# Filter loads of four groups moved into the edge stage, and three regroupings in a quantised feed-forward: a ViT block on one core

### What is the reference?

```python
h = edge_sum(gray(x))                      # x (16,3,256,256): two 3x3 Scharr maps, |a| + |b|, halved
u = layernorm(layernorm(h)) * gamma + beta
h = h + causal_conv(u, K) + D * u          # K (256 positions, 256 channels) from 64 complex modes, by FFT
v = act_quant(layernorm(h))                # round(v * 127 / rowmax), per token
g = silu(v @ ternary(w_gate).T); p = g * (v @ ternary(w_up).T)      # 256 -> 1024
out = h + act_quant(p) @ ternary(w_down).T                          # 1024 -> 256
```

### Which lines change?

The filter taps are split and written to HBM two units earlier in the edge loop (filter_largest and filter_parts at k = 11 and 12; state_weights goes to k = 14). The loads of groups 0 to 3 are issued ahead of the loads of the up and down weights; their slots lie in other parts of the tile toe, and the clearing of the slots is reordered. In the feed-forward the inverse roots of tiles 16 to 31 are computed in four calls of 4 tiles, the result scales in pairs of tiles after the pair's quantising, tile 30 is turned two places earlier, and some row maxima are taken over four tiles in one instruction.

```diff
-    CLEAR_AT = {6: 0, 8: 1, 10: 5}
+    CLEAR_AT = {6: 2, 8: 3, 10: 5}
+    GT = 8
+    ROOTS_AT = {9: 2 * GT, 11: 5 * GT // 2, 17: 3 * GT, 19: 7 * GT // 2}
+    TURN_AT = {1: 30, 3: 31}
-    LARGEST_IN = ({3: (0, 1), 4: (1, 2), 5: (2, 4)}, {1: (0, 1), 2: (1, 2), 3: (2, 3), 4: (3, 4)})
-    SCALES_IN = (5, 4)
+    LARGEST_IN = ({3: ((0, 2),), 4: ((2, 2),), 5: ((4, 4),)}, {3: ((0, 4),), 5: ((4, 4),)})
+    SCALES_IN = (5, 5)
-        slot32 = [toe[:, i * BLOCKS:(i + 1) * BLOCKS] for i in range(TS - 1)] + [gray_b[:, :]]
+        slot32 = [toe[:, i * BLOCKS:(i + 1) * BLOCKS] for i in (2, 3, 1, 0, 4)] + [gray_b[:, :]]
@@ sync
-            for i in range(3):
-                load_weights(i)
+            load_weights(0)
             sp.wait_ge(s_kpair, 1)
             sp.dma_start(filters..., kpair...).then_inc(s_kd, 16)
             sp.wait_ge(s_kd, 16)
+            for i in range(2):
+                load_toeplitz(i)
             sp.wait_ge(s_seamd, 16)
-            for i in range(TS):
+            load_toeplitz(2)
+            sp.wait_ge(s_powT, 1)
+            load_toeplitz(3)
+            for i in range(1, 3):
+                load_weights(i)
+            for i in range(4, TS):
                 load_toeplitz(i)
@@ gpsimd
-            clear(2)
-            clear(3)
+            clear(0)
+            clear(1)
...
                     pool.wait_ge(s_glo, NU)
+                    pool.wait_ge(s_powT, 1)
                     clear(CLEAR_AT[i])
...
             for n in range(NT + 1):
+                if n == NT - 1:
+                    quantize(n - 1)
                 if n > LAG + 1 and n % 2:
                     add_down(n - LAG - 2)
...
-                if n == 9:
-                    deviations(slice(2 * GT, NT))
+                if n in ROOTS_AT:
+                    deviations(slice(ROOTS_AT[n], ROOTS_AT[n] + GT // 2))
                 if r < NT // GT - 1 and c == 6:
                     group_scales(r + 1)
-                if n == NT - 1:
-                    quantize(n - 1)
-                if n and n % 4 == 0 and n < NT:
-                    down_scales(n - 4, 4)
-                if n in (NT - 2, NT):
+                if n >= 2 and n % 2 == 0:
+                    if n < NT:
+                        quantize(n - 2)
+                        quantize(n - 1)
                     down_scales(n - 2, 2)
-                if n >= 2 and n % 2 == 0 and n < NT:
-                    quantize(n - 2)
-                    quantize(n - 1)
@@ tensor
             def powers_transposed():
                 pe.wait_ge(s_pow, 1)
-                pe.wait_ge(s_kmax, 1)
+                pe.wait_ge(s_kpair, 1)
...
             def largest_tap():
-                pe.wait_ge(s_sw, 1)
+                pe.wait_ge(s_kmax, 1)
...
                 if k == 10:
+                    largest_tap()
+                if k == 11:
+                    largest_spread()
+                if k == 13:
                     powers_transposed()
-                if k == 11:
-                    largest_tap()
-                if k == 13:
-                    largest_spread()
...
             for c in range(LAG):
-                if c >= LAG - TURN - 1 and c < LAG - 1:
-                    turn(NT - LAG + c + 1)
+                if c in TURN_AT:
+                    turn(TURN_AT[c])
                 step(NT // GT, c, False)
@@ vector
                 if k == 11:
+                    filter_largest()
+                if k == 12:
+                    filter_parts()
+                if k == 14:
                     state_weights()
-                if k == 12:
-                    filter_largest()
...
-                if k == 14:
-                    filter_parts()
...
-            def largest(r, i):
+            def largest(r, i, count):
-                dve.wait_ge(s_cen, GT * r + i + 2 - FIRST)
+                dve.wait_ge(s_cen, GT * r + i + count - FIRST)
...
-                V.tensor_reduce(fam[:, i:i + 2], cen_slots(r, i, 2), ...).then_inc(s_fam, 1)
+                V.tensor_reduce(fam[:, i:i + count], cen_slots(r, i, count), ...).then_inc(s_fam, count // 2)
```

More of the change, by code:

```diff
@@ L69, in build_vit_block @@
     NT = B * S2
-    GT = 8
     LAG = 5
@@ L1693, in stats @@
                 tail_stats(GT // 2 * r + i).then_inc(s_fst, 1)
-            def largest(r, i):
-                dve.wait_ge(s_cen, GT * r + i + 2 - FIRST)
+            def largest(r, i, count):
+                dve.wait_ge(s_cen, GT * r + i + count - FIRST)
                 if r >= 1:
                     dve.wait_ge(s_gsc, 3 * r)
-                V.tensor_reduce(fam[:, i:i + 2], cen_slots(r, i, 2), axis=AX.X, op=ALU.max, apply_absolute_value=True).then_inc(s_fam, 1)
+                V.tensor_reduce(fam[:, i:i + count], cen_slots(r, i, count), axis=AX.X, op=ALU.max, apply_absolute_value=True)\
+                    .then_inc(s_fam, count // 2)
             def token_scales_of(tiles, cols, s_xsc):
@@ L1750, in pieces @@
                     for i in range(FIRST, GT, 2):
-                        largest(0, i)
+                        largest(0, i, 2)
                         yield
@@ L1759, in pieces @@
                 if r < NT // GT - 1:
-                    for i in range(*LARGEST_IN[min(r, 1)].get(c, (0, 0))):
-                        largest(r + 1, 2 * i)
+                    for i, count in LARGEST_IN[min(r, 1)].get(c, ()):
+                        largest(r + 1, i, count)
                         yield
```

### Where does the old version spend its time?

One profiled execution on the slowest core, in us unless ns is written; L12 is line 12 of the kernel. 1 busy time (PEld: TensorE's weight loads), 2 busy tenths in 40 slices (PEclk: granted clock), 3 DMA queues, 4 the chain that ended last, 5 costly groups with the idle time before them and its releaser, 6 DMA issues. The chain is left out here.

```text
span 266.2 us, 5484 instructions
## 1 busy us (share of the span) xinstructions
PE 228.4 (86%) x1862; PEld 135.8 (51%) x1862; DVE 222.3 (83%) x379; ACT 181.7 (68%) x310; POOL 194.8 (73%) x302
## 2 busy tenths in 40 slices
PE   0499999999983899799999659598888999999975
PEld 0144544544431666487787423255555665566654
DVE  3888787997979929376589998999998899999993
ACT  5454446469999686349991349949785896877733
POOL 8547789589999799999940066867898566976682
PEclk9999999999998999799999967999999999999999
DMA  6899977480769999999999000333439755557564
GB/s 197 258 317 281 289 229 241 129 270 2 260 181 221 219 219 219 219 191 221 174 234 146 0 2 0 62 67 72 99 83 156 166 131 118 118 131 167 133 155 165
DMA packets 78122, 43.55 MB, mean 164 GB/s; under 512 B 42509, under 2 KB 77709, under 8 KB 78095
## 3 DMA queue, kind: packets, MB, share of 16 engines
q1 hardware_dynamic: 78088, 43.22, 71.5%
q10 hardware_dynamic: 10, 0.03, 0.0%
HBM read 29.31 MB, written 4.49 MB: 127 GB/s over the span
## 5 line engine op out<-in xcount | busy, mean ns | idle before, releaser
L1158 PE MATMUL psum<-mixed,bparts 128*128 128x512 f16 x288 | 66.1, 390 | 10.2 <-POOL mixed L685 10.2
L1158 PEld LDWEIGHTS psum<-mixed,bparts 128*128 128x128 f16 x288 | 28.4, 99 | 45.6 <-POOL mixed L685 10.2
L836 POOL TENSOR_SCALAR toe<-toe,ptm 128x1024 f16<-128x1024 f32 x31 | 34.8, 1123 | 8.5 <-DVE ptm L1791 4.1
L1775 DVE TENSOR_TENSOR toe<-psum,raw 128x1024 f32<-128x1024 f32 x30 | 36.7, 1222 | 3.7 <-ACT raw L1089 2.4
L1089 ACT ACTIVATE raw<-psum,gsc 128x1024 f32<-128x1024 f32 x32 | 35.8, 1117 | 1.8 <-PE psum L1321 1.7
L1779 DVE TENSOR_REDUCE ptm<-toe 128x1 f32<-128x1024 f32 x30 | 36.4, 1214 | 0.6
L1321 PE MATMUL psum<-wgT,mixed 128*128 128x512 bf16 x128 | 34.5, 394 | 2.8 <-ACT raw L1089 2.8
L1321 PE MATMUL psum<-wuT,mixed 128*128 128x512 bf16 x128 | 33.7, 387 | 0.0
L1344 PE MATMUL psum<-wdT,toe 128*128 128x256 f16 x256 | 33.1, 273 | 0.0
L1662 DVE SCALAR_TENSOR_TENSOR h<-psum,ksc,h 128x512 f32<-128x512 f32 (+2 forms) x17 | 18.5, 1091 | 16.7 <-PE psum L1270 11.9
L761 POOL TENSOR_TENSOR h<-h,bias 128x512 f32<-128x512 f32 x16 | 31.7, 2021 | 0.1
(11 more groups left out here) (216 smaller groups left out, 496.8 us busy)
## 6 DMA issues: line engine op xcount, KB each, us to landing
img<-in_x_dram SPq DMA_DIRECT2D x16, 768.0 KB, 6.8
toe<-filters SPq DMA_DIRECT2D x14, 512.0 KB, 9.7
out_dram<-h SPq DMA_DIRECT2D x32, 128.0 KB, 2.0
toe<-filters SPq DMA_DIRECT2D x14, 256.0 KB, 10.6
raw<-in_L_ffn_w_gate_dram SPq DMA_DIRECT2D x1, 1024.0 KB, 7.2
img<-in_L_ffn_w_up_dram SPq DMA_DIRECT2D x1, 1024.0 KB, 5.6
img<-in_L_ffn_w_down_dram SPq DMA_DIRECT2D x1, 1024.0 KB, 7.8
gray_b<-filters SPq DMA_DIRECT2D x2, 512.0 KB, 9.5
```

Source lines behind the costliest of these rows:

```text
L836: pool.tensor_scalar(pq[:, n % QR, :], prod[:, n % PR, :], ptm[:, 2, n % TR:n % TR + 1], HMAGIC, op0=ALU.mult, op1=ALU.add).then_inc(s_pq, 1)
L1158: last = T.matmul(dst, bparts[:, bp, 3 * o + dx, :], gparts[:, u % PS, gp, :, dx:dx + H], start=(dx + i == 0), stop=(dx + i == 4))
L1775: V.tensor_tensor(prod[:, n % PR].rearrange("p (j n) -> p j n", j=2), psum[:, 2 + 2 * (n % 2):4 + 2 * (n % 2), :], gate[:, n % 2].rearrang ...
```

### How long did it take before?

| | before |
|---|---|
| median of 3 runs (lowest, highest) | 266.42 us (265.32 to 267.27) |
| the profiled execution's own time | 267.99 us |
| its span | 266.2 us |
| PE, DVE busy | 228.4 us (86%), 222.3 us (83%) |
| POOL, ACT busy | 194.8 us (73%), 181.7 us (68%) |
| DMA bytes, mean rate | 43.55 MB, 164 GB/s |

### What happened to the run time?

Change in run time: +1.9%.

| | before | after |
|---|---|---|
| median (lowest to highest), us | 266.27 (265.32 to 267.27) | 271.47 (270.08 to 272.05) |
| ratio, 95% interval | | 1.0187 (1.0129 to 1.0245) |
| the profiled execution's own time, span | 267.99, 266.2 | 270.08, 268.1 |
| GpSimd busy | 194.8 us | 200.3 us |

The kernel became 1.9% slower.

What follows compares the result with a forecast made beforehand. The prediction took TensorE and VectorE as nearly balanced in the feed-forward, with VectorE the next limit, and counted 0 us for the edge half. Gains of 1.5 + 0.8 + 0.6 = 2.9 us from 266.4 gave 263.5 us, range 261.0 to 266.0.

Steps and rivals of the forecast that it cites:

- the shifted work lies in slack and costs 0 us: Edge loop: filter_parts two units earlier delays a gray map and token statistics on VectorE 1 to 2 us, costing 0.
- The way to the other side: Before the convolution: filter loads delay the seam patch, statistics and first state product slip 3 us; 267.5 us; slower chance 0.06.
- That earlier filters gain nothing: Convolution: TensorE waits for no filter load, its only listed wait being 1.1 us for zlo; counted 0 us.
- The 10 us: SyncE's loads before the change: 10 us lie between the weight loads' issue and the next free stretch of filters.
- the queue's lead over TensorE: Convolution: the filter queue is already ahead of TensorE and gains nothing from earlier loads; 0 us.
- The 2.9 us forecast from the feed-forward: Feed-forward to the end: 1.5 us, 0.8 us and 0.6 us gained, 2.9 us in all.
- the roots: Feed-forward, GpSimd: the 2.90 us power cut to four columns takes some 0.7 us; about 2.2 us leave, 1.5 counted.
- VectorE as the next limit: Feed-forward: VectorE, with little idle time, takes over as limit, so only 1.5 us of about 2.2 us is counted.
- The 0.6 us for wider maxima and an earlier stall: Feed-forward: fewer, wider row maxima and one earlier stall gain 0.6 us.
- the 0.8 us forecast: End of the kernel: scales moved behind quantising, with the earlier turn of tile 30, gain 0.8 us.

### Why was the prediction wrong?

**The outcome and its cause.** The change made the kernel slower, from 266.27 to 271.47 us, where 263.5 us had been forecast. The cause is the edge half: alone it took 271.58 us against 266.57, while the feed-forward half alone took 265.45, ratio 0.9981 (0.9944 to 1.0019). The loss arises at the hand-over to the convolution: TensorE's wait for the last tokens' normalisation grew from 5.3 to 10.3 us. About 2.1 us of this came with the filter split, which held up maps that ScalarE needs, and 2.9 us from a 4 KB patch that stood behind the early filter loads. Another 1.5 us of TensorE's time went inside the edge maps.

In the trace of the edge half alone the first state product began at 89.79 us, against 83.12 with the feed-forward half alone, whose edge stage is that of before, and the first operation on the down weights, behind the convolution, at 157.28 against 150.29. So 6.7 us were lost before the convolution and nearly nothing in it. From 90 to 100 us TensorE's granted clock was 0.84 in the edge half's trace, in part the lower of its two levels (1.2 and 2.4 GHz), and 1.00 in the other; in the 10 us before, TensorE had been busy for 0.2 and 6.7 us. Even so the stretch from the first state product to the down weights took 67.5 and 67.2 us, so the clock adds little to the loss.

The split and the new order of loads cost by themselves too. The filter split two units earlier, with the old order of loads, took 269.80 us (3.2 us more than before); the new order of loads, with the old split, 269.42 us (2.8 us more). Together they lost 5.0 us, a little under the sum. With the order alone the first state product began on time (83.14 us), and the stretch from there to the down weights took 71.1 us; it had taken 67.2 to 69.1 us in the two traces whose edge stage and convolution are those of before.

**The forecast that the shifted work lies in slack and costs 0 us failed; this is the step that mattered.** It took 1 to 2 us of delay on VectorE as free. The last gray map came 3.2 us later (it started at 69.39 us, not 66.16), and the engine behind it had no slack: ScalarE was busy for 19.45 of the 20 us from 60 to 80 us before, and for 16.29 in the changed kernel. The three operations of the split also became longer at the new place. VectorE before, then after:

```profile
72.14 0.35 DVE L1516 TENSOR_SCALAR toe<-toe,ksc 128x256 f32<-128x256 f32 x1
72.53 0.46 DVE L1518 CAST kpair<-toe 128x256 f16<-128x256 f32 x1
73.03 0.73 DVE L1519 TENSOR_TENSOR kpair<-toe,kpair 128x256 f16<-128x256 f32 x1
```

```profile
65.06 0.93 DVE L1523 TENSOR_SCALAR toe<-toe,ksc 128x256 f32<-128x256 f32 x1
66.02 1.27 DVE L1525 CAST kpair<-toe 128x256 f16<-128x256 f32 x1
67.32 1.45 DVE L1526 TENSOR_TENSOR kpair<-toe,kpair 128x256 f16<-128x256 f32 x1
```

They went from 1.5 to 3.7 us in sum. GpSimd's timeline at the new place is filled with long element-wise operations, of which two stand here:

```profile
65.79 1.18 POOL L693 TENSOR_TENSOR mixed<-gray_b,mixed 128x512 f16<-128x512 f32 x1
66.98 1.20 POOL L699 TENSOR_TENSOR zlo<-z,zhi 128x512 f16<-128x512 f32 x1
```

At the old place GpSimd's operations were on 8 columns, and the longest was a power:

```profile
71.24 1.80 POOL L552 TENSOR_TENSOR nr<-nr,half_power 128x8 f32<-128x8 f32 x1
```

The Trainium skill, "SBUF — State Buffer", section "Who interferes with whom", says that a VectorE operation with two SBUF inputs contends with a GpSimd operation that reads SBUF, that one in a two-port mode contends with GpSimd too, and that there the first to issue blocks the other for its whole length. The trace agrees for these operations, as two of VectorE's end 0.3 and 0.6 us behind GpSimd's two (67.29 after 66.97, 68.77 after 68.18), but not for the power on 8 columns, beside which the first two of the old place's operations kept their short times (the third began as it ended); there the measurement decides. No run here took GpSimd's work away, so that it made the split longer is argued, not shown. Behind the split ScalarE stood 3.2 us for the last gray map, GpSimd 2.6 us for ScalarE, and TensorE 1.5 us for an edge map. TensorE's wait for the first state product went from 5.3 to 7.4 us when the split alone was moved. Putting the split one slot later removed the gray map's stall and still took 269.74 us with a wait of 7.3 us: ScalarE then stood 2.5 us for an edge map, and was busy for 16.99 of the same 20 us. The wait ends behind ScalarE in both: VectorE's last statistics stood 0.8 and 2.0 us for a row that ScalarE copies. That no other place for the split would have been free wasn't tried.

**The way to the other side was named, and undervalued.** The prediction described that loads in front of the seam patch would delay VectorE's statistics by 3 us, and gave slower by over 1% a chance of 0.06. It happened, and by nearly that size: issued 2.8 us later than before (75.11 against 72.31 us) and then 6.94 us in flight, the patch held the statistics until 82.08 us, and the wait at the hand-over rose to 10.3 us. With the loads held until the patch had landed, it was used 1.5 us after its issue and the wait fell to 7.4 us; the kernel took 269.78 us. The patch is thus one part of 2.9 us, not the whole; the forecast had counted nothing for the split and the order beside it. The Trainium skill, "DMA: Bandwidth & Descriptors", section "Issuing engines are not separate DMA queues", says that DMAs of SyncE and ScalarE run on the same 16 engines and interleave; the 6.94 against 1.5 us of a 4 KB transfer agree with that.

**That earlier filters gain nothing, as TensorE waits for none, was right, but only half.** The 10 us that the forecast read between the weight loads and the first filter load were 8.9 (66.88 to 75.82 us), which changes nothing here. It missed that putting four groups in front of the weights pushes all later groups behind them, and took the queue's lead over TensorE as safe. With the order changed alone, TensorE waited 4.5 us for filters, up to 3.0 us at once. In the changed kernel that wait isn't listed: the earlier split starts the loads sooner (70.8 instead of 75.0 us), and TensorE comes to them later. That these two hide the wait is read from the traces, not tried.

**The 2.9 us forecast from the feed-forward failed as well.** The half alone gained 1.1 us by the medians, with an interval that includes none. The mis-sized term is the roots: a power over 4 columns took up to 1.05 us, not the 0.7 that dividing 2.90 us by four gives, so four of them cost more than the one. With the operations behind each and the scales of every pair, GpSimd's busy time from 185 to 225 us rose from 30.1 to 35.1 us, and a pair with roots takes 6.60 us, where TensorE's steps in the undisturbed stretch of before take 2.82 us a tile, 5.64 a pair. The forecast saw VectorE as the next limit; on the chain that ended last in the changed kernel GpSimd stands alone from 186.0 to 204.9 us. TensorE's waits for transposed tiles therefore went from 6.8 us in six to 6.5 us in nine: the one long stall was spread, not removed. That the roots rather than the scales do this is read from the traces; it wasn't tried alone. The 0.6 us for wider maxima and an earlier stall had no row behind it, and no run tried it alone: one maximum over four tiles took 1.21 us where two over two had taken 0.67 each. At the very end the reordered scales and the earlier turn gave half of the 0.8 us forecast: from the last pair's scale on VectorE to the last addition it takes 10.06 us (255.38 to 265.44), before 10.49 us (253.09 to 263.58).

### What carries over to other kernels?

Slack of an engine is that of everything that stands behind the moved work in its queue, and of the engines that wait for it: here VectorE had room, and ScalarE, which it feeds, had none. Read the slack with the durations of the new place, and look at what the other engines do there. Before loads are put earlier, look for small DMAs with a waiting engine in the same stretch, and for the loads that now come later. Before a long operation of an in-order engine is split, price a piece from a row of about its size; here four pieces together cost more than the whole.

### What did the runs show of the hardware that was not expected?

A 4 KB DMA issued by ScalarE took 6.94 us while SyncE's 256 and 512 KB loads were being issued, 3.2 us beside two weight loads of 1 MB, and at most 1.5 us with the loads held. GpSimd's power took about 1.05 us for 4 columns, 1.66 to 1.80 us for 8 and 2.90 us for 16: by these, an estimate of about 0.4 us fixed and 0.16 us a column. A VectorE cast of 256 columns took 0.46 us beside GpSimd's operations on 8 columns and 1.27 us beside those on 512; that these are the reason wasn't tried.
